# A DLRM tower on one core: the fourth block takes eight one-hot tables instead of nine, and the ending's pieces stand in another order

## The chip, the cores and the metric

The kernel runs on one core of a Trainium2 chip, in one launch. The metric is the device time of an execution in microseconds (us).

## What is computed

`ids` has 2048 rows and 26 columns, one column for each of 26 tables with rows of 128 fp32 values (1000 to 125000 rows). Row by row:

```python
e = stack([tbl_f[ids[:, f]] for f in range(26)], axis=1)      # 2048 x 26 x 128
sd = einsum('bfd,bd->bf', e, dense)                           # 26
ss = einsum('bfd,bgd->bfg', e, e); pairs = ss[:, iu, ju]      # 325, f < g
h = concatenate([dense, sd, pairs, dense], axis=1)            # 607
h = maximum(h @ W_top1 + b_top1, 0); h = maximum(h @ W_top2 + b_top2, 0)
y = h @ W_top3
```

## The kernel before

**Tiles, blocks, groups.** The 2048 rows are 16 tiles of 128 rows. Two tiles are a block (8 blocks, counted from 0 in the code; the "fourth block" is tiles 6 and 7). The MLP and the pair features work on groups of tiles, `GROUPS`: seven groups of two tiles, then two groups of one. In the ending, a, b, c are the groups 5, 6 and 7, and g is group 8, which is the last tile.

**Two ways to fetch a table row.** For each tile, 26 table rows per sample are needed. Most come by gathers on GpSimd (L489): one instruction fetches 128 rows of one table into `rows_in`, a ring of eight buffers, each for four features. TensorE transposes such a group of four into `turn_ps` (`turn`, L511), and ScalarE copies it to `vecs` (L866). TensorE's turn waits for the semaphore `landed` of the buffer, and the gather waits until TensorE has turned what lay in the buffer eight groups before. The tables of `HOT` come in the other way, by one-hot matmuls: VectorE compares a block's ids with the row numbers (`hots`, L732), and TensorE multiplies the table, kept in two parts, with the result (L528 and L530, a step being one chunk of 125 rows and two matmuls of 256 columns). Two tables are a unit; ScalarE copies a unit out of PSUM (`picked`, L843) and then to `vecs` (`place`, L881). `HOT_TABLES` says for each block how many of the list `HOT` come by one-hot: before `[8, 8, 9, 9, 9, 9, 9, 8]`. The ninth is table 6, with 1250 rows, so 10 steps. A tile with eight such tables has 18 gathers, one with nine has 17; both make five groups of turns, the last of three or of two.

**After the fetch.** For each tile TensorE makes 128 small products in four bursts of 32 (`products`, L547, each entered in the profile as more than one matmul). VectorE copies them to `gram` (L743). `rows` (L564, then copies L695 on ScalarE for the first and third fill, on VectorE for the second and fourth) and `pairs` (L576, copies L757) bring the pair features into columns. `layer1` (L591 and L595, relu L905), `layer2` (L611, relu L911) and `layer3` (L622, copy L916) are the MLP. `rows`, `pairs` and the layers share two banks `mlp_ps`, alternately, in the order in which they stand in the program. The last tile has functions of its own: `wide1` (L637 and L640), `last_rows` (L652, copies L704) and `last_pairs` (L662, copies L781).

**What sets the order.** All engines walk one list of pieces. Between two bursts of products stand pieces from `between(t, i)`: pick steps by the curve `steps_after`, turns of the next tile by `TURN_AFTER`, and what `after` has. The pick steps run ahead of the tiles, those of the fourth block stand between burst 2 of tile 2 and burst 0 of tile 4. For the last three tiles the list is written out by hand in `ending()`, which returns the pieces between the bursts (`END`) and the tail behind the last burst. Each engine does its share of a piece in the list's order, so that an order on TensorE is one on ScalarE and VectorE too.

Of the kernel before, what the change touches and what calls it, by code (L numbers as in the profile page):

```python
# [49 lines left out]
ACT_LOADS = [0, 2, 4]  # L50

HOT = [0, 7, 8, 10, 15, 22, 23, 24, 6]
HOT_TABLES = [8, 8, 9, 9, 9, 9, 9, 8]
GROUPS = [2, 2, 2, 2, 2, 2, 2, 1, 1]
KR, KR_A = 125, 112

# [12 lines left out]
def dlrm_kernel(nc, dense, ids, id_columns, tables, w1, b1, w2, b2, w3, out):  # L69
# [8 lines left out]
    CH = 3  # L78
# [4 lines left out]
    BLOCKS = TILES // BLOCK  # L83
    assert len(HOT_TABLES) == BLOCKS and max(HOT_TABLES) == NH
    chunks = [tables[f].shape[0] // KR for f in HOT]
# [6 lines left out]

    units = [(n, range(i, min(i + 2, HOT_TABLES[n]))) for n in range(BLOCKS) for i in range(0, HOT_TABLES[n], 2)]
    UNITS = len(units)
# [19 lines left out]
    for t in range(TILES):  # L114
        arrive = [0] + [f + 1 for f in range(F) if f not in HOT[:HOT_TABLES[t // BLOCK]]]
        members.append([arrive[g:g + GATHER_GROUP] for g in range(0, len(arrive), GATHER_GROUP)])
# [20 lines left out]
    def steps_after(t, i):  # L137

        b = t * BURSTS + i + 1
        if b <= RAMP:  # L140
            x = b * (PER_BLOCK + RAMP)
        else:
            x = RAMP * (RAMP + PER_BLOCK) + RAMP * (b - RAMP) * (FLAT - RAMP - PER_BLOCK) // (FLAT - RAMP)
        n, k = divmod(x + RAMP, RAMP * PER_BLOCK)
        here, then = steps_to[units_to[min(n + 1, BLOCKS)]], steps_to[units_to[min(n + 2, BLOCKS)]]
        return here + (then - here) * k // (RAMP * PER_BLOCK)
# [18 lines left out]
    layer2_of = lambda g: [("layer2", g, m) for m in range(M2)]  # L165
    layer3_of = lambda g: [("layer3", g, 0)]
    after = {(t, i): [] for t in range(TILES) for i in range(BURSTS)}
    before = {t: [] for t in range(TILES + 1)}
    late = {part: [] for part in ("layer1", "layer2", "layer3")}
    for i in range(HOT_TABLES[1], NH):  # L170
        after[0, 1 + 2 * (i - HOT_TABLES[1])] += [("table", i, 0)]
    after[2, 0] += [("w1_add", 0, 0)]
    G = len(GROUPS)
    LAST = TILES - 1
# [24 lines left out]
    def ending():  # L199

        left = [("pick", LAST - 2, s) for s in range(steps_after(LAST - 3, BURSTS - 1), STEPS)]
        taken = [0]

        def some(n):
            n = min(n, len(left) - taken[0])
            taken[0] += n
            return left[taken[0] - n:taken[0]]

        def placed(first):
            done = left[taken[0] - 1][2] + 1 if taken[0] else left[0][2] if left else STEPS  # L210
            return range(first, sum(steps_to[u + 1] <= done or not left for u in range(units_to[BLOCKS - 1], UNITS)))

        a, b, c = G - 4, G - 3, G - 2
        rows_b, pairs_b, l1_a, l2_a = rows_of(b), pairs_of(b), layer1_of(a), layer2_of(a)
        rows_c, pairs_c, l1_b, l2_b = rows_of(c), pairs_of(c), layer1_of(b), layer2_of(b)
        l1_c, l2_c = layer1_of(c), layer2_of(c)
        turn = lambda t, g: [("turn", t, g)] if g < len(members[t]) else []
        place = lambda t, which: [("place", t, which)]
        out = {(LAST - 2, i): some(2) for i in range(BURSTS - 1)}
        early = placed(0)  # L220
        x = place(LAST - 1, early) + some(1) + l1_a[:1] + rows_b[:1] + some(1) + l1_a[1:2] + rows_b[1:2]
        x += turn(LAST - 1, 0) + l1_a[2:3] + rows_b[2:3] + some(1) + l1_a[3:] + rows_b[3:] + turn(LAST - 1, 1) + some(2)
        x += l2_a[:1] + pairs_b[:1] + some(2) + turn(LAST - 1, 2) + l2_a[1:] + pairs_b[1:2] + some(2)
        x += turn(LAST - 1, 3) + layer3_of(a) + left[taken[0]:] + pairs_b[2:]
        taken[0] = len(left)
        x += place(LAST - 1, placed(len(early))) + turn(LAST - 1, 4)
        out[LAST - 2, BURSTS - 1] = x
        out[LAST - 1, 0] = place(LAST, range(UNITS - units_to[BLOCKS - 1])) + l1_b[:1]
        out[LAST - 1, 1] = l1_b[1:2]
        out[LAST - 1, 2] = l1_b[2:3]  # L230
        x = turn(LAST, 0) + l1_b[3:] + rows_c[:1] + l2_b[:1] + rows_c[1:2] + l2_b[1:] + rows_c[2:3] + turn(LAST, 1)
        x += layer3_of(b) + rows_c[3:] + turn(LAST, 2) + pairs_c + l1_c[:1] + turn(LAST, 3) + l1_c[1:3] + turn(LAST, 4)
        out[LAST - 1, BURSTS - 1] = x
        g = G - 1
        for i in range(BURSTS):
            out[LAST, i] = []
        out[LAST, 1] = l1_c[3:]
        tail = [("wide1", g, 0), ("last_rows", g, 0), ("last_rows", g, 1), ("last_copy", g, 0), ("last_copy", g, 1)]
        tail += l2_c[:1] + [("last_pairs", g, 0), ("last_pairs", g, 1), ("wide1", g, 1)] + l2_c[1:]
        tail += [("last_pairs", g, 2), ("wide1", g, 2)] + layer3_of(c) + [("wide1", g, 3)]  # L240
        return out, tail + layer2_of(g) + layer3_of(g)

    END, before[TILES] = ending()

    def between(t, i):
# [9 lines left out]
    def at_first():  # L255

        out = []
        n = steps_after(0, -1)
        table_after = {chunk_at[i] - 3 * HOT_WIDE: i for i in range(2, HOT_TABLES[1])}
        assert max(table_after) < n  # L260
# [728 lines left out]
```

How the kernel before makes its waits and increments, by code:

```python
        def wait_taken(eng, number):  # L366
            eng.wait_ge(bank_taken[number % 2], number // 2 + 1)
# [39 lines left out]
        @block.sync  # L408
# [3 lines left out]
            def load_dense(t):  # L412
                k = group_at[t]
                if k >= E_RING:
                    sp.wait_ge(turned, k - E_RING + 1)
                sp.dma_start(rows_in[:, k % E_RING, 0, :],
                             dense.rearrange("(p t) d -> t p d", t=TILES)[t]).then_inc(dense_landed[t % 2], 16)
# [1 line left out]
            def load_ids(u):  # L419
                if u >= ID_RING:
                    sp.wait_ge(hot_made, hots_to[u - ID_RING + 1])
                m = len(units[u][1])
                sp.dma_start(id_rows[:, u % ID_RING, 0:m * WIDE].rearrange("p (m n) -> p m n", m=m),
                             unit_ids(u).unsqueeze(0).to_broadcast([P, m, WIDE])
                             ).then_inc(id_rows_landed[u % ID_RING], 16)
# [4 lines left out]
            load_ids(1)  # L430
            load_table(sp, 3)
            load_ids(2)
            load_table(sp, 5)
            load_table(sp, 6)
            load_dense(1)
            load_table(sp, 7)
            load_ids(3)
            for i in range(HOT_TABLES[1], NH):
                if room_of[i] in room_of[:i]:
                    sp.wait_ge(table_lo, lows_to[1 + max(k for k in range(i) if room_of[k] == room_of[i])])
                load_table(sp, i)
            load_ids(4)
            sp.dma_start(w1_dense[:, :], w1[0:D, :]).then_inc(weights_landed, 16)
```

## Time and profile before

| | us |
|---|---|
| three timed executions | 404.27, 402.68, 394.15 |
| their median | 402.68 |
| the profiled execution | 395.93 |
| its span, first to last instruction | 394.1 |
| its mean granted TensorE clock | 0.991 of full |
| TensorE (PE) busy, matmuls | 360.9 (92%) |
| GpSimd (POOL) busy | 263.4 (67%) |
| VectorE (DVE) busy | 229.9 (58%) |
| ScalarE (ACT) busy | 183.4 (47%) |

All durations below are from the profiled execution. PE is TensorE, DVE VectorE, ACT ScalarE, POOL GpSimd, SPq the queue of SyncE. A matmul's duration reaches from its issue to its end, and matmuls overlap, so the distance of two starts is what one costs in a row of them. "issue" is time in which an engine waited for nothing that the profile shows.

### The profile page before, as it was taken

The numbers are of one execution on the slowest core, as the hardware profiler recorded it, in microseconds if no ns is written. First come the engines' busy times: TensorE is split into PE (matmuls) and PEld (weight loads), VectorE is DVE, ScalarE is ACT, GpSimd is POOL, SyncE is SP. The second block draws the span as 40 slices with busy tenths as digits, with TensorE's granted clock in tenths as the row PEclk, the third lists the DMA queues.
The fourth block names the chain that finished last, engine by engine and source line by source line (L and its number), as shares of the span: only waits on it lengthen the run. The fifth ranks groups of instructions, "written<-read, shape, count | busy, mean of one in ns | idle before, by whom it ended". The sixth has DMA issues, their size and how long they took to land.

```text
span 394.1 us, 14059 instructions
## 1 busy us (share of the span) xinstructions
PE 360.9 (92%) x6257; PEld 328.0 (83%) x6257; DVE 229.9 (58%) x329; ACT 183.4 (47%) x517; POOL 263.4 (67%) x286
## 2 busy tenths in 40 slices
PE   0857879999999999999999999999999999998876
PEld 0756869999899999999889988999899888786875
DVE  2989868998847598346744574546544752112040
ACT  3496462545234362354535462546255636435232
POOL 3777777777777777777777777777777777760000
PEclk9999999999999999999999999999999999999699
DMA  6999834535523432333324333232652221120000
GB/s 193 233 246 250 173 99 101 137 99 93 97 76 88 87 97 85 80 90 90 84 68 81 89 77 88 68 90 61 110 80 65 62 56 50 55 57 0 2 4 1
DMA packets 24635, 36.08 MB, mean 92 GB/s; under 512 B 6876, under 2 KB 18396, under 8 KB 24576
## 3 DMA queue, kind: packets, MB, share of 16 engines
q1 hardware_dynamic: 15218, 15.42, 19.8%
q0 software_dynamic: 8896, 18.24, 17.3%
q10 hardware_dynamic: 462, 1.54, 1.5%
q8 instruction: 49, 0.80, 0.8%
q14 instruction: 10, 0.08, 0.1%
HBM read 35.16 MB, written 0.01 MB: 89 GB/s over the span
## 4 chain that ended last, share of the span: by engine, by line
PE 82%; DMA 5%; DVE 5%; ACT 3%; issue 2%; SPq 1%; POOL 0%; DVEq 0%
PE pick_ps L528 17%; PE pick_ps L530 15%; PE gram_ps L547 12%; PE mlp_ps L595 10%; PE turn_ps L511 10%; PE mlp_ps L611 7%; PE mlp_ps L591 4%; DMA vecs<-tbl 4%; PE mlp_ps L576 3%; PE mlp_ps L564 3%; DVE tab_lo L720 2%; DVE hots L732 2%; DMA rows_in<-tbl,ids_sb 2%; PE mlp_ps L622 1%; PE pick_ps L640 1%
## 5 line engine op out<-in xcount | busy, mean ns | idle before, releaser
L489 POOL DMA_INDIRECT rows_in<-tbl,ids_sb x278 | 262.5, 944 | 88.9 <-issue 81.7
L732 DVE TENSOR_TENSOR hots<-id_rows,row_of 125x1024 fp32r<-125x1024 int32 (+1 forms) x151 | 171.8, 1172 | 86.1 <-PE pick_ps L530 84.9
L528 PE MATMUL pick_ps<-hots,tab_hi 125*128 125x256 f32 x578 | 160.0, 311 | 18.8 <-DVE hots L732 18.1
L530 PE MATMUL pick_ps<-hots,tab_lo 125*128 125x256 f32 x578 | 145.9, 286 | 0.0
L528 PEld LDWEIGHTS pick_ps<-hots,tab_hi 125*128 125x128 f32 x578 | 111.9, 194 | 24.7 <-issue 19.7
L530 PEld LDWEIGHTS pick_ps<-hots,tab_lo 125*128 125x128 f32 x578 | 112.4, 194 | 0.8
L866 ACT COPY vecs<-turn_ps 128x128 f32<-128x128 f32 (+3 forms) x148 | 62.3, 509 | 60.1 <-PE turn_ps L511 59.8
L547 PEld LDWEIGHTS gram_ps<-vecs 128*26 128x26 f32 x4096 | 43.1, 103 | 16.3 <-issue 4.5
L547 PE MATMUL gram_ps<-vecs 128*26 128x26 f32 x4096 | 51.9, 191 | 4.9 <-issue 1.8
L511 PE MATMUL turn_ps<-ident,rows_in 128*128 128x128 f32 x294 | 48.8, 285 | 3.6 <-issue 1.5
L595 PE MATMUL mlp_ps<-pairs_col,w_pairs 117*128 117x256 f32 (+1 forms) x192 | 45.5, 375 | 0.0
L595 PEld LDWEIGHTS mlp_ps<-pairs_col,w_pairs 117*128 117x128 f32 x192 | 36.1, 198 | 4.5
L511 PEld LDWEIGHTS turn_ps<-ident,rows_in 128*128 128x128 f32 x294 | 32.2, 141 | 4.8 <-issue 1.6
L843 ACT COPY picked<-pick_ps 128x512 f32<-128x512 f32 (+1 forms) x37 | 20.7, 560 | 27.8 <-PE pick_ps L530 27.4
L905 ACT ACTIVATE hidden<-mlp_ps,b_sb 128x256 f32<-128x256 f32 (+1 forms) x32 | 14.8, 462 | 40.6 <-PE mlp_ps L595 40.6
L611 PE MATMUL mlp_ps<-hidden,w_sb 128*128 128x256 f32 (+1 forms) x144 | 30.8, 358 | 1.2 <-ACT hidden L924 0.5
L743 DVE COPY gram<-gram_ps 128x416 f32<-128x416 f32 x32 | 18.8, 586 | 22.4 <-PE gram_ps L547 22.3
L881 ACT COPY vecs<-picked 128x128 f32<-128x128 f32 (+2 forms) x83 | 30.3, 528 | 0.1
L695 ACT COPY pairs_row<-mlp_ps 64x104 f32<-64x104 f32 (+20 forms) x128 | 26.7, 209 | 5.6 <-PE mlp_ps L564 4.3
L611 PEld LDWEIGHTS mlp_ps<-hidden,w_sb 128*128 128x128 f32 x144 | 24.0, 190 | 4.0 <-issue 0.7
L695 DVE COPY pairs_row<-mlp_ps 64x72 f32<-64x72 f32 (+9 forms) x80 | 16.3, 204 | 13.3 <-PE mlp_ps L564 12.4
L757 DVE COPY pairs_col<-mlp_ps 117x256 f32<-117x256 f32 (+1 forms) x24 | 9.7, 406 | 17.9 <-PE mlp_ps L576 17.8
(54 smaller groups left out, 173.5 us busy)
## 6 DMA issues: line engine op xcount, KB each, us to landing
id_rows<-id_columns SPq DMA_DIRECT2D x32, 256.0 KB, 5.2
rows_in<-tbl,ids_sb POOLq DMA_INDIRECT x278
rows_in<-dense SPq DMA_DIRECT2D x16, 64.0 KB
vecs<-tbl SPq DMA_DIRECT2D x2, 448.0 KB
w_pairs<-W_top SPq DMA_DIRECT2D x3, 234.0 KB
id_rows<-id_columns SPq DMA_DIRECT2D x5, 128.0 KB, 3.1
w_pairs<-tbl SPq DMA_DIRECT2D x1, 560.0 KB
hidden<-tbl SPq DMA_DIRECT2D x1, 560.0 KB
```

Of the source, the lines that this page charges most:

```text
L489: nc.gpsimd.indirect_dma_start(rows_in[:, k % E_RING, i, :], None, tables[f], bass.IndirectOffsetOnAxis(ap=ids_sb[:, t * F + f:t * F + f + ...
L511: mm = nc.tensor.transpose(turn_ps[:, i * P:(i + 1) * P], rows_in[:, k % E_RING, i, :], ident[:, :])
L528: nc.tensor.matmul(out, tab_hi[0:KR, chunk_at[i] + c, :], hots[0:KR, a % HOT_RING, k, :], start=(c == 0), stop=False)
L530: mm = nc.tensor.matmul(out, tab_lo[0:KR, chunk_at[i] + c, :], hots[0:KR, a % HOT_RING, k, :], start=False, stop=(c == chunks[i] - 1))
L547: mm = nc.tensor.matmul(gram_ps[h][QUAD * j:QUAD * j + C, q * C:(q + 1) * C], flat[:, s * V + 1:(s + 1) * V], flat[:, s * V:s * V + C], st ...
L595: mm = nc.tensor.matmul(mlp_ps[b][:, 0:n], w1_pairs[0:PC, c, m * P:(m + 1) * P], pairs_col[0:PC, c, 0:GROUPS[g], :, :].rearrange("p k j q ...
L611: mm = nc.tensor.matmul(mlp_ps[b][:, 0:n], w2_sb[:, k, m * P:(m + 1) * P], h1[:, k, hid(g):hid(g) + n], start=(k == 0), stop=(k == M1 - 1))
L695: op = copy(pairs_row[0:w, :, first_pair[f]:first_pair[f] + C - f], src[:, :, f:C])
L732: nc.vector.tensor_tensor(hots[0:KR, a % HOT_RING, 0:w, :], id_rows[0:KR, u % ID_RING, at:at + WIDE].unsqueeze(1).to_broadcast([KR, w, WIDE]),
L843: nc.scalar.copy(picked[:, n % PICK_RING, a:b + 1:max(1, b - a), :], pick_ps[u % 2][:, 0:len(pair) * WIDE].rearrange("p (m n) -> p m n", n ...
L866: op = nc.scalar.copy(slot[:, :, pos:pos + n], turn_ps[:, i * P:(i + n) * P].rearrange("p (v s) -> p s v", v=n))
L881: op = nc.scalar.copy(slot_vecs(t)[:, :, pos:pos + m], picked[:, n % PICK_RING, at:at + m, k * P:(k + 1) * P].rearrange("p v s -> p s v"))
```

## The change

`HOT_TABLES` gives the fourth block eight tables, so that table 6 is gathered for tiles 6 and 7. The planner follows: 568 steps instead of 578, 36 units instead of 37, 280 gathers instead of 278. In `ending()`, pieces of the last tiles change places.

```diff
-HOT_TABLES = [8, 8, 9, 9, 9, 9, 9, 8]
+HOT_TABLES = [8, 8, 9, 8, 9, 9, 9, 8]
...
-        x += turn(LAST - 1, 3) + layer3_of(a) + left[taken[0]:] + pairs_b[2:]
+        x += turn(LAST - 1, 3) + layer3_of(a) + left[taken[0]:]
         taken[0] = len(left)
-        x += place(LAST - 1, placed(len(early))) + turn(LAST - 1, 4)
+        x += place(LAST - 1, placed(len(early))) + turn(LAST - 1, 4) + pairs_b[2:]
...
-        x = turn(LAST, 0) + l1_b[3:] + rows_c[:1] + l2_b[:1] + rows_c[1:2] + l2_b[1:] + rows_c[2:3] + turn(LAST, 1)
-        x += layer3_of(b) + rows_c[3:] + turn(LAST, 2) + pairs_c + l1_c[:1] + turn(LAST, 3) + l1_c[1:3] + turn(LAST, 4)
+        x = l1_b[3:] + turn(LAST, 0) + rows_c[:1] + l2_b[:1] + rows_c[1:2] + turn(LAST, 1) + l2_b[1:] + rows_c[2:]
+        x += turn(LAST, 2) + layer3_of(b) + pairs_c + turn(LAST, 3) + l1_c[:2] + turn(LAST, 4) + l1_c[2:3]
...
-        tail += l2_c[:1] + [("last_pairs", g, 0), ("last_pairs", g, 1), ("wide1", g, 1)] + l2_c[1:]
-        tail += [("last_pairs", g, 2), ("wide1", g, 2)] + layer3_of(c) + [("wide1", g, 3)]
-        return out, tail + layer2_of(g) + layer3_of(g)
+        tail += l2_c[:1] + [("last_pairs", g, 0), ("last_pairs", g, 1)] + l2_c[1:] + [("last_pairs", g, 2)]
+        tail += [("wide1", g, part) for part in range(1, CH + 1)]
+        return out, tail + layer3_of(c) + layer2_of(g) + layer3_of(g)
```

GpSimd's whole list, the end of it (L477 makes row numbers at the start, L489 is the gathers):

```order
 L477 IOTA row_of_i 128x8
 L477 IOTA row_of_i 128x10
-L489 DMA rows_in<-tbl,ids_sb 128x128 x278
+L489 DMA rows_in<-tbl,ids_sb 128x128 x280
 L276 UNCONDITIONAL_BRANCH
```

Two gathers more stand in the list, one in tile 6 and one in tile 7, and everything behind them comes two places later.

TensorE between the last burst of tile 14 and the first layer-1 pieces of group c, before (L511 turns of tile 15, L591 and L595 layer 1, L564 fills of `rows`, L611 layer 2, L622 layer 3):

```order
L511 MATMUL turn_ps<-ident,rows_in 128x128 x4
L591 MATMUL mlp_ps<-dense_col,w_dense 128x256
L595 MATMUL mlp_ps<-pairs_col,w_pairs 128x256 x3
L564 MATMUL mlp_ps<-ident,gram 128x128 x2
L611 MATMUL mlp_ps<-hidden,w_sb 128x256 x4
L564 MATMUL mlp_ps<-ident,gram 128x128 x2
L611 MATMUL mlp_ps<-hidden,w_sb 128x256 x4
L564 MATMUL mlp_ps<-ident,gram 128x128 x2
L511 MATMUL turn_ps<-ident,rows_in 128x128 x4
L622 MATMUL mlp_ps<-w_sb,hidden 128x1 x4
L564 MATMUL mlp_ps<-ident,gram 64x128
L511 MATMUL turn_ps<-ident,rows_in 128x128 x4
```

and now, from the layer-1 piece on:

```order
L591 MATMUL mlp_ps<-dense_col,w_dense 128x256
L595 MATMUL mlp_ps<-pairs_col,w_pairs 128x256 x3
L511 MATMUL turn_ps<-ident,rows_in 128x128 x4
L564 MATMUL mlp_ps<-ident,gram 128x128 x2
L611 MATMUL mlp_ps<-hidden,w_sb 128x256 x4
L564 MATMUL mlp_ps<-ident,gram 128x128 x2
L511 MATMUL turn_ps<-ident,rows_in 128x128 x4
L611 MATMUL mlp_ps<-hidden,w_sb 128x256 x4
L564 MATMUL mlp_ps<-ident,gram 128x128 x2
L564 MATMUL mlp_ps<-ident,gram 64x128
L511 MATMUL turn_ps<-ident,rows_in 128x128 x4
L622 MATMUL mlp_ps<-w_sb,hidden 128x1 x4
```

The first turn went behind the layer-1 piece, the second ahead of the second layer 2, the last fill ahead of the third turn, and the layer 3 behind it.

TensorE's tail (L662 `last_pairs`, L640 `wide1`, L611 and L622 layers 2 and 3 of groups c and g):

```order
 L662 MATMUL turn_ps<-ident,pairs_row 117x32 x4
 L662 MATMUL gram_ps<-ident,pairs_row 117x32 x4
-L640 MATMUL pick_ps<-pairs_col,w_pairs 128x128 x4
 L611 MATMUL mlp_ps<-hidden,w_sb 128x128 x4
 L662 MATMUL gram_ps<-ident,pairs_row 117x32 x4
-L640 MATMUL pick_ps<-pairs_col,w_pairs 128x128 x4
+L640 MATMUL pick_ps<-pairs_col,w_pairs 128x128 x12
 L622 MATMUL mlp_ps<-w_sb,hidden 128x1 x2
-L640 MATMUL pick_ps<-pairs_col,w_pairs 128x128 x4
 L611 MATMUL mlp_ps<-hidden,w_sb 128x128 x8
 L622 MATMUL mlp_ps<-w_sb,hidden 128x1 x2
```

The three pieces of L640 stand in a row now, behind all of `last_pairs`, and the layer 3 of group c stands between them and the layer 2 of the last group.

## Rows read from the trace of the kernel before

**Rows 1.** The page: 40 slices, costliest groups (busy, mean ns, idle before), DMA issues
```profile
PE   0857879999999999999999999999999999998876
...
POOL 3777777777777777777777777777777777760000
...
L489 POOL DMA_INDIRECT rows_in<-tbl,ids_sb x278 | 262.5, 944 | 88.9 <-issue 81.7
L732 DVE TENSOR_TENSOR hots<-id_rows,row_of 125x1024 fp32r<-125x1024 int32 (+1 forms) x151 | 171.8, 1172 | 86.1 <-PE pick_ps L530 84.9
...
id_rows<-id_columns SPq DMA_DIRECT2D x32, 256.0 KB, 5.2
```

**Rows 2.** Timeline of POOL, 280 to 315 us: start, us, instruction, idle before
```profile
303.43 0.95 POOL L489 DMA_INDIRECT rows_in<-tbl,ids_sb  x1 [0.30 <-issue]
304.68 0.94 POOL L489 DMA_INDIRECT rows_in<-tbl,ids_sb  x1 [0.30 <-issue]
```

**Rows 3.** The chain that ended last, 85 to 110 us: start, us, what
```profile
90.95 0.12 PE pick_ps L528
...
91.91 0.45 PE turn_ps L511 x4
...
94.94 6.02 DMA rows_in<-tbl,ids_sb
```

**Rows 4.** Timeline of PE, 85 to 125 and 305 to 394 us
```profile
101.01 0.55 PE L511 MATMUL turn_ps<-ident,rows_in 128*128 128x128 f32 x3 [0.56 <-DMA rows_in<-tbl,ids_sb]
...
309.42 0.66 PE L511 MATMUL turn_ps<-ident,rows_in 128*128 128x128 f32 x4
```

**Rows 5.** Timeline of PE, 340 to 394 us, brackets: idle before and releaser
```profile
342.66 0.55 PE L511 MATMUL turn_ps<-ident,rows_in 128*128 128x128 f32 x3
344.03 0.98 PE L547 MATMUL gram_ps<-vecs 128*26 128x26 f32 x64 [0.82 <-ACT vecs L866]
...
353.02 0.66 PE L511 MATMUL turn_ps<-ident,rows_in 128*128 128x128 f32 x4
...
355.98 1.99 PE L611 MATMUL mlp_ps<-hidden,w_sb 128*128 128x256 f32 x8 [0.34 <-ACT hidden L905]
...
358.53 1.99 PE L611 MATMUL mlp_ps<-hidden,w_sb 128*128 128x256 f32 x8 [0.32 <-ACT hidden L911]
...
363.40 0.63 PE L511 MATMUL turn_ps<-ident,rows_in 128*128 128x128 f32 x4 [0.64 <-ACT vecs L866]
...
366.65 0.77 PE L591 MATMUL mlp_ps<-dense_col,w_dense 128*128 128x128 f32 x2 [0.43 <-DVE pairs_col L757]
...
373.30 1.27 PE L547 MATMUL gram_ps<-vecs 128*26 128x26 f32 x128 [0.82 <-ACT vecs L866]
...
383.00 1.16 PE L640 MATMUL pick_ps<-pairs_col,w_pairs 117*128 117x128 f32 x8 [1.04 <-DVE pairs_col L781]
...
386.50 0.50 PE L622 MATMUL mlp_ps<-w_sb,hidden 128*128 128x1 f32 x4
...
388.55 2.02 PE L611 MATMUL mlp_ps<-hidden,w_sb 128*128 128x128 f32 x16 [0.55 <-ACT hidden L924]
```

**Rows 6.** DMA of 300 to 312 us: busy tenths of 40 slices
```profile
DMA  5100620052002500350007000600491004400330
```

**Rows 7.** Timeline of ACT, 305 to 394 us
```profile
353.93 0.80 ACT L866 COPY vecs<-turn_ps 128x128 f32<-128x128 f32 x2
...
355.82 1.89 ACT L695 COPY pairs_row<-mlp_ps 32x104 f32<-32x104 f32 x8
```

**Rows 8.** Windows of 5 us: busy (x) of each engine, granted clock, DMA, GB/s
```profile
355.00:360.00 5.00, 4.33 (x21) 3.25 (x21) 1.66 (x8) 2.66 (x10) 0.00 (x0) 1.00 0.00 0
360.00:365.00 5.00, 4.11 (x29) 3.38 (x28) 0.64 (x4) 3.24 (x13) 0.00 (x0) 0.93 0.00 0
365.00:370.00 5.00, 4.57 (x23) 4.46 (x23) 0.58 (x2) 0.78 (x2) 0.00 (x0) 0.50 0.01 3
370.00:375.00 5.00, 4.18 (x149) 3.90 (x149) 0.38 (x1) 1.68 (x5) 0.00 (x0) 0.89 0.00 0
```

## The prediction

> **What bounds the kernel now.** I began with the page's forty slices and costliest groups [rows 1]. The reader is to see two engines without a pause: TensorE stands at 9 tenths from the seventh slice to the thirty-sixth, and GpSimd at 7 tenths from the second to the thirty-sixth. GpSimd's 7 is not a 7 in truth. Its one long group, 278 gathers, has 262.5 us of busy time and 88.9 us of idle time before it, of which 81.7 is "issue", the fixed gap between two instructions; 262.5 + 88.9 = 351 us is all it does until it stops near 353 us. VectorE, by contrast, waits for TensorE (84.9 us before the one-hot compares), so it is no bound. Next I read both engines as timelines and set them side by side. On GpSimd one gather starts 1.25 us after the other (303.43, 304.68) [rows 2], and I found the same pitch in every stretch that I looked at, whatever TensorE did. So GpSimd has a timetable of its own, and TensorE has another. They touch where TensorE transposes a group of gathered rows: that must wait for the group's last gather. In before they touch twice for real, at 94.94 and 101.01 us; the chain of waits through 101 us runs over a gather that took 6.02 us from its start [rows 3]. From there TensorE falls behind GpSimd and the distance widens, then it narrows again. The tightest place behind 101 us is the transposes for tile 13, group 3: last gather started at 304.68, transposed at 309.42 [rows 2, 4], 4.74 us after the start. That place decides this forecast. The last stretch, from 353 us, is a chain of small steps over TensorE, ScalarE and VectorE, with gaps that the timeline names [rows 5].
>
> **Part 1, table 6 leaves the fourth block: TensorE.** 1250 rows are 10 chunks of 125, and each chunk is two matmuls. Their mean of some 0.3 us is latency; on the chain one follows the other at 0.12 us [rows 3]. 10 x 2 x 0.12 = 2.40 us go. Tiles 6 and 7 each get one more transpose. Four of them take 0.45 us on the chain [rows 3], so 2 x 0.11 = 0.22 us come. Net -2.2 us of TensorE's own work. The planner gives the ten steps to the bursts after product burst 2 of tile 2, so all of it falls behind the wait at 101.01 and is had by about 133 us. Three compares on VectorE, one copy out of PSUM on ScalarE and one load of ids on SyncE's queue go too; these engines wait for TensorE, so I take nothing for them. Were they the cover of something, it would be below 0.4 us (a compare is 1.17 us on an engine with 84.9 us of such waits).
>
> **Part 1: GpSimd.** 278 gathers become 280. At 1.25 us each, everything after tile 7 is 2.5 us later on a timetable that never pauses. So the distance between the two shrinks by 2.2 + 2.5 = 4.7 us. Take tile 13, group 3: the last gather will start at 304.68 + 2.50 = 307.18. What lies between that start and the transpose at the least? No row shows it for an idle queue. From below: in 300 to 312 us the DMA digits (0.3 us each) show a burst of 1 or 2 digits for each gather [rows 6], and the one that I take for 304.68 is over at about 306.6, 1.9 us after its start, to which the semaphore must be added. From above: 6.02 us, as at 101 us [rows 3], while loads of id rows (256 KB, 5.2 us each [rows 1]) were under way. I take 2.6 us, near the lower end, since in this stretch only gathers and one 64 KB load run. That gives 309.8. TensorE alone would be there at 309.42 - 2.2 = 307.2. It waits, and goes on at 309.8, **0.4 us later than before**. So the 2.2 us are not only lost, there is a small debit: the bounds for this term are -0.3 (1.9 us) and +3.8 (6.02 us). After this nothing binds: group 4's two gathers land by 309.68 + 2.6 = 312.3, and are wanted at 313.4; tile 14's 18 gathers follow at 1.25 us and are all issued by 334, while their last transposes stand at 342.66 [rows 5]. The remaining picks and the fill of the eighth block are the same instructions.
>
> **Part 2, the order of the ending, up to 353 us.** The last pair transposes of group b now come behind the last turn of tile 14. TensorE waited there for ScalarE (0.82 us up to 344.03 [rows 5]), which first empties the picks. What stands before the wait is the same work in another order: 0.
>
> **Part 2, 353 to 373 us.** Worked on before's clock. The layer-1 piece runs 353.0 to 354.8, then the transposes of tile 15 to 355.3; the first fill goes to 355.7, and the 0.34 us before L611 at 355.98 are gone. But ScalarE now empties in another order: relu (to 355.4), tile 15's first copies (0.80 us [rows 7] and 0.27 for the dense one), and only then the fill's eight copies of 1.89 us [rows 7], so to 358.4 instead of 357.7. The second fill, which TensorE could now begin at 357.5, needs the bank that the first one fills (the banks alternate, and layer 2 has the other), so it goes at 358.4, 0.9 us of new wait. From here: second fill and turn to 359.5, layer 2 to 361.3 (its 0.32 us gap is gone), third fill to 361.6, a wait for ScalarE's relu, fourth fill and turn to 362.9, layer 3 behind the third fill's copies (1.5 us) at 363.5 to 364.5. The pair transposes start at 364.5 in place of 363.96: +0.5. Then the new place of the turns covers the 0.43 us before 366.65, and the 0.82 us before 373.30 is covered by a layer-1 piece, short of 0.3 us of copying. Sum: -0.4 us at the products of tile 15; the bounds are +0.6 (the ScalarE delay kept, the covers short) and -2.0 (all five gaps of 355.98, 358.53, 363.40, 366.65 and 373.30, 2.55 us, nearly gone).
>
> **Part 2, the tail.** Before: L640 waits 1.04 us for VectorE (383.00), and the short layer 3 stands at 386.50 in the row, 0.37 us, ahead of the last L640. Now the second L611 fills the first gap and the short layer 3 stands in the gap of 0.55 us before 388.55, which is there in any case while the relu runs. The last four pair transposes need ScalarE's last copy (382.8), and are reached at 382.9. -1.04 - 0.37 = -1.4 us, with bounds of -0.8 and -1.6.
>
> **Sum.** +0.4 - 0.4 - 1.4 = -1.4 us. The profiled execution took 395.93 us, of which 394.1 are the span and 1.8 lie around it; so 394.5 us. That execution is 6.75 us under the median of the three timed ones (402.68; the lowest was 394.15). They stand at two levels, 394 to 396 and 402 to 404, and one trace cannot say what makes the second. Two of four executions are on each. I forecast on the level that I can see; on the other the same change would give about 401.
>
> **A rule against the trace.** The row: the turn at 101.01 came 6.02 us after the last gather's start, while rows of ids were loading, and the chain shows nothing else [rows 3]. The Trainium skill, "DMA: Bandwidth & Descriptors", SWDGE vs HWDGE vs iDMA, says that each DMA engine takes turns between the queue fed by GpSimd and the ones fed by SyncE. By that rule a gather beside an id load is late again wherever the two meet. That is the third rival below; it doesn't touch the sum, since the last id load is over by then.
>
> **Rivals.** (a) *The gathers do not bind.* If gathers land faster than I take it and the id loads that slow them no longer meet them, TensorE keeps most of its 2.2 us: 395.93 - 1.8 - 2.2 = 391.9. Against it stand the 4.74 us of [rows 2, 4]. (b) *The clock.* The granted clock was 0.93, 0.50 and 0.89 in the 5 us windows from 360, 365 and 370 us [rows 8]: 0.7 + 5.0 + 1.1 = 6.8 us at 1.2 GHz, behind a stretch in which TensorE was busy for 4.33 and 4.11 of 5 us. If the closer order keeps it at 2.4 GHz, half of that, 3.4 us, is gained: 391.1. The Trainium skill, "TensorE: Matmul & The Clock Gate", Part 1, has the clock follow how busy TensorE was just before; the row agrees. Against it: the new order has gaps of its own there. (c) *Slower.* A load of ids or dense rows falls beside the gathers of tile 13, and the last of group 3 takes 6.02 us, not 2.6: TensorE goes on 3.8 us later than before, and with -0.4 - 1.4 the run takes 397.9. It is slower from the point where that gather takes over 4.0 us. For it: VectorE releases the id loads earlier now by up to 2.2 us while gathers come 2.5 us later, so what met before needs not meet now, and the reverse. (d) *The new order of the ending loses on ScalarE what it saves,* +0.4 + 0.6 - 0.8 = +0.2: 396.1, no change.
>
> **How the numbers follow.** Forecast 0.45, (a) 0.15, (b) 0.10, (c) 0.18, (d) 0.12. The likeliest has a range of its own from 393.0 to 395.8. Over the cases it goes from 391 to 398; the second level of the runs, if it carries the median, adds 401 and a little. I give 391.0 to 402.5. About 2% is what a measurement of this kernel can tell from no change, its own runs being 2.5% apart. No case alone is over 2% from 395.93 (387.9 or 403.9). Faster by over 2% needs (a) and (b) together, or a median on the other level than before's 402.68, as 394.5 against it is 2.0%: 0.15. Slower by over 2%: 0.04. Same: 0.81.
>
> **What would show it.** GpSimd's group x280 with its end near 355.5. L528 and L530 x568. A new row on TensorE, L511 waiting for the gathers' DMA, near 308 us, of about 2.5 us in one or in a few pieces from 280 us on; if it isn't there, (a) is right, and the term +0.4 wrong. If its piece in tile 13 ends later than 310.5, (c). In the tail no idle time before L640, and the last L611 13.9 us behind the first product of tile 15 (before 388.55 - 373.30 = 15.25). If the granted clock has no dip behind 360 us, (b). A fill on TensorE that waits about 0.9 us for ScalarE's L695 shows the ending's debit.

## The result and the profile after

The changed kernel took 392.74 us in the median of 14 runs (391.15 to 395.6), the kernel before 399.69 us in the median of 14 (394.15 to 404.75). Compared with executions disturbed in neither, the ratio is 0.9897, with a 95% interval of 0.987 to 0.9924: about 4 us faster, clear of noise, and under the 2% at which it would be called faster. The forecast was 394.5 us. The profiled execution took 393.58 us (span 391.9), where that of before took 395.93: 2.35 us less, of the same sign as the 1.4 us of the forecast, and somewhat more.

The page of the changed kernel, against [rows 1]:

```profile
PE   0777879999999999999999999999999999998986
...
POOL 3777777777777777777777777777777777772000
PEclk9989978999999999999999999999999999999699
...
L489 POOL DMA_INDIRECT rows_in<-tbl,ids_sb x280 | 264.6, 945 | 89.6 <-issue 82.9
...
L528 PE MATMUL pick_ps<-hots,tab_hi 125*128 125x256 f32 x568 | 159.4, 314 | 17.2 <-DVE hots L732 16.9
```

Two gathers more, and GpSimd's work is 264.6 + 89.6 = 354.2 us, 2.8 more than before: its timetable still has no pause. What the reader should also see is the line PEclk. In this execution the clock was already down twice in the first 61 us, which before's execution was not; TensorE got to tile 2 2.6 us later (85.39 against 82.76), and yet was on time later on. Next, GpSimd and TensorE at tile 13, in the timelines, against [rows 2, 4]:

```profile
306.17 0.94 POOL L489 DMA_INDIRECT rows_in<-tbl,ids_sb  x1 [0.30 <-issue]
307.42 0.95 POOL L489 DMA_INDIRECT rows_in<-tbl,ids_sb  x1 [0.30 <-issue]
```
```profile
310.04 0.66 PE L511 MATMUL turn_ps<-ident,rows_in 128*128 128x128 f32 x4 [0.31 <-DMA rows_in<-tbl,ids_sb]
```

The last gather of the group starts at 307.42 (forecast 307.18), and TensorE's transpose, which had not waited before, now waits for it and goes on at 310.04 (forecast 309.8; before 309.42). The chain that ended last says the same: from 268.69 to 308 us it now runs over GpSimd's gathers, one after the other, and ends in this landing:

```profile
306.17 0.94 POOL rows_in L489
307.42 2.38 DMA rows_in<-tbl,ids_sb
```

The ending, on TensorE's timeline, against [rows 5]:

```profile
344.42 0.95 PE L547 MATMUL gram_ps<-vecs 128*26 128x26 f32 x64 [0.92 <-ACT vecs L866]
...
352.69 0.73 PE L547 MATMUL gram_ps<-vecs 128*26 128x26 f32 x64
...
358.66 0.44 PE L564 MATMUL mlp_ps<-ident,gram 128*128 128x128 f32 x2 [0.75 <-ACT pairs_row L695]
...
361.83 0.30 PE L564 MATMUL mlp_ps<-ident,gram 128*64 128x128 f32 x1 [0.35 <-ACT hidden L911]
...
363.19 1.05 PE L622 MATMUL mlp_ps<-w_sb,hidden 128*128 128x1 f32 x8 [0.63 <-ACT pairs_row L695]
364.18 2.14 PE L576 MATMUL mlp_ps<-ident,pairs_row 32*117 32x32 f32 x12
...
372.33 1.27 PE L547 MATMUL gram_ps<-vecs 128*26 128x26 f32 x128
...
383.03 2.94 PE L640 MATMUL pick_ps<-pairs_col,w_pairs 117*128 117x128 f32 x24
385.81 0.50 PE L622 MATMUL mlp_ps<-w_sb,hidden 128*128 128x1 f32 x4
386.52 2.02 PE L611 MATMUL mlp_ps<-hidden,w_sb 128*128 128x128 f32 x16 [0.21 <-ACT hidden L924]
```

The three gaps of the middle are new and stand where the forecast put them: 0.75 us for ScalarE's first fill (0.9 expected), 0.35 for its relu, 0.63 for its third fill. Behind 364.18 there is no gap up to 372.33; before there were two, 0.43 and 0.82 us. L640 is one row without idle time ahead of it, and the short L622 stands in the relu's gap.

From these rows the 2.2 us of span are: +0.4 us at the last product burst of tile 14 (352.69 against 352.3), -1.3 us from there to the first product of tile 15 (19.64 against 20.98 us), -1.2 us behind it (19.6 against 20.8 us). They do not explain why the medians lie 7 us apart. Twelve experiments were made, first of all for that.

### The profile page after: what moved, and what is told of

It is laid out like the page before. It is cut to its first block, busy times and chain, and to the rows that moved or that the text cites. A ratio compares the mean times of both kernels' runs of the same rounds, so it can differ in the third digit from the quotient of the medians.

```text
span 391.9 us, 14013 instructions
## 1 busy us (share of the span) xinstructions
PE 361.8 (92%) x6239; PEld 329.2 (84%) x6239; DVE 227.2 (58%) x326; ACT 182.3 (46%) x512; POOL 265.4 (68%) x288
## 3 DMA queue, kind: packets, MB, share of 16 engines
q0 software_dynamic: 8960, 18.37, 18.3%
## 4 chain that ended last, share of the span: by engine, by line
PE 76%; POOL 7%; issue 5%; DMA 4%; ACT 4%; DVE 3%; SPq 1%; DVEq 0%
PE pick_ps L528 16%; PE pick_ps L530 14%; PE gram_ps L547 11%; PE mlp_ps L595 9%; PE turn_ps L511 9%; POOL rows_in L489 7%; PE mlp_ps L611 6%; DMA vecs<-tbl 3%; PE mlp_ps L591 3%; PE mlp_ps L576 3%; PE mlp_ps L564 2%; DVE tab_lo L720 1%; PE mlp_ps L622 1%; DVE hots L732 1%; ACT tab_hi L827 1%
## 5 line engine op out<-in xcount | busy, mean ns | idle before, releaser
L489 POOL DMA_INDIRECT rows_in<-tbl,ids_sb x280 | 264.6, 945 | 89.6 <-issue 82.9
L732 DVE TENSOR_TENSOR hots<-id_rows,row_of 125x1024 fp32r<-125x1024 int32 (+1 forms) x148 | 169.2, 1174 | 91.5 <-PE pick_ps L530 88.0
L547 PEld LDWEIGHTS gram_ps<-vecs 128*26 128x26 f32 x4096 | 44.1, 103 | 16.7 <-issue 5.8
L547 PE MATMUL gram_ps<-vecs 128*26 128x26 f32 x4096 | 53.1, 191 | 5.1 <-issue 2.7
L511 PE MATMUL turn_ps<-ident,rows_in 128*128 128x128 f32 x296 | 49.8, 288 | 3.1 <-issue 2.1
L595 PE MATMUL mlp_ps<-pairs_col,w_pairs 117*128 117x256 f32 (+1 forms) x192 | 45.5, 375 | 0.0
L595 PEld LDWEIGHTS mlp_ps<-pairs_col,w_pairs 117*128 117x128 f32 x192 | 36.1, 199 | 4.5
L511 PEld LDWEIGHTS turn_ps<-ident,rows_in 128*128 128x128 f32 x296 | 33.0, 143 | 4.2 <-issue 1.6
L611 PE MATMUL mlp_ps<-hidden,w_sb 128*128 128x256 f32 (+1 forms) x144 | 30.8, 358 | 0.2 <-ACT hidden L924 0.2
L611 PEld LDWEIGHTS mlp_ps<-hidden,w_sb 128*128 128x128 f32 x144 | 24.0, 190 | 2.6 <-issue 0.3
L864 ACT COPY dense_col<-turn_ps 128x128 f32<-128x128 f32 x16 | 4.2, 266 | 40.1 <-PE turn_ps L511 40.1
```

The costliest lines, as they stand in the source:

```text
L489: nc.gpsimd.indirect_dma_start(rows_in[:, k % E_RING, i, :], None, tables[f], bass.IndirectOffsetOnAxis(ap=ids_sb[:, t * F + f:t * F + f + ...
L511: mm = nc.tensor.transpose(turn_ps[:, i * P:(i + 1) * P], rows_in[:, k % E_RING, i, :], ident[:, :])
L547: mm = nc.tensor.matmul(gram_ps[h][QUAD * j:QUAD * j + C, q * C:(q + 1) * C], flat[:, s * V + 1:(s + 1) * V], flat[:, s * V:s * V + C], st ...
L595: mm = nc.tensor.matmul(mlp_ps[b][:, 0:n], w1_pairs[0:PC, c, m * P:(m + 1) * P], pairs_col[0:PC, c, 0:GROUPS[g], :, :].rearrange("p k j q ...
L611: mm = nc.tensor.matmul(mlp_ps[b][:, 0:n], w2_sb[:, k, m * P:(m + 1) * P], h1[:, k, hid(g):hid(g) + n], start=(k == 0), stop=(k == M1 - 1))
L732: nc.vector.tensor_tensor(hots[0:KR, a % HOT_RING, 0:w, :], id_rows[0:KR, u % ID_RING, at:at + WIDE].unsqueeze(1).to_broadcast([KR, w, WIDE]),
```

## The experiments

Each is timed beside fresh runs of the kernel before. With each run comes its mean granted clock; that is what the second reading rests on. Beside the twelve experiments the kernel before ran 93 times (with e0), from 393.8 to 408.2 us, median 399.2. The experiments ran on three chips (e0 to e3, e4 to e7, e8 to e11), so that two of them from different groups are safer to compare by their ratios to before than by their medians.

**e0, the kernel before, unchanged.** No edit.

> The kernel before, unchanged, as a control: ratio 1.00 within 0.5%. What it is for: each of its runs comes with its mean granted clock. The fourteen timed runs of before lie between 394.2 and 404.8 us, those of the changed kernel between 391.2 and 395.6. Theory C (the clock): the runs above 400 us have a mean clock of 0.97 or less, 0.02 below the others, for 8 us of difference. Theory N (something other than the clock): the clock is the same, 0.98 to 0.99, in runs of 395 and of 402 us.

Measured: 399.99 us (396.98 to 408.17), ratio 1.0014 (0.9971 to 1.0057). The five runs above 401 us have clocks of 0.959, 0.965, 0.967, 0.955 and 0.960, the others 0.964 to 0.987. So theory C holds for the top of the spread in e0. The profile taken was one of these long ones (span 400.9, clock 0.959), and shows the place. Windows of 5 us, against [rows 8] (stretch and its length; busy us of TensorE, its weight loads, VectorE, ScalarE and GpSimd; granted clock; DMA share, GB/s), and TensorE's tail:

```profile
375.00:380.00 5.00, 3.90 (x230) 3.38 (x218) 1.18 (x2) 0.37 (x1) 0.00 (x0) 1.00 0.01 3
380.00:385.00 5.00, 3.96 (x36) 3.73 (x35) 3.04 (x14) 3.12 (x15) 0.00 (x0) 1.00 0.03 5
385.00:390.00 5.00, 5.00 (x27) 4.71 (x25) 0.29 (x1) 0.37 (x1) 0.00 (x0) 0.54 0.00 0
390.00:395.00 5.00, 4.45 (x21) 4.18 (x20) 0.61 (x2) 0.79 (x3) 0.00 (x0) 0.50 0.00 0
```
```profile
384.33 1.16 PE L640 MATMUL pick_ps<-pairs_col,w_pairs 117*128 117x128 f32 x8 [1.04 <-DVE pairs_col L781]
...
390.58 2.06 PE L640 MATMUL pick_ps<-pairs_col,w_pairs 117*128 117x128 f32 x8
393.18 3.75 PE L611 MATMUL mlp_ps<-hidden,w_sb 128*128 128x128 f32 x16 [0.55 <-ACT hidden L924]
```

From 385 us to the end the granted clock is at its lower level, 1.2 GHz, right behind ten microseconds in which TensorE was busy for 3.90 and 3.96 of 5. The same instructions take 2.06 for 1.16 us and 3.75 for 2.02. The stretch from tile 15's first product to the end took 26.4 us, where it took 20.8 in the execution on which the forecast rested. That is the larger part of what I had called the second level and could not name. What it does not show is why the clock fell in this execution: the profile on which the forecast rested has the same gap of 1.04 us and is busy for 4.05 and 3.96 of 5 us in the windows from 375 and 380 us, e4's for 3.78 and 3.96, and in both the clock stayed at 1.00.

**e1, the tables only** (the first line of the diff; the ending stays).

> Only the number of one-hot tables, ending as before. Theory G (the gathers' timetable sets TensorE's at tile 13, as predicted): +0.4 us against a run of before without early loss, and up to -2.2 us where TensorE was late anyway by 2 us or more, since then the gathers don't bind; so between -0.5% and +0.1% in the fast runs. On TensorE an L511 waits for the gathers' DMA near 308 us. Rival A (the gathers don't bind): -2.2 us, -0.55%, no such wait. Rival S (the ninth table in the fourth block is what makes before's runs spread): its runs lie within 5 us of each other, as the changed kernel's do.

Measured: 399.45 us, ratio 1.004 (0.9989 to 1.0092), against 400.35 for before: a little above theory G's range, which the interval still includes, and no gain that could be told from nothing. Three of twelve runs at a clock of 0.964 or less, and its profile has the slow tail (26.3 us) too. Rival S falls. The profile's timeline shows the wait at its place and ending at its time (309.8 us forecast), with 0.80 us where 2.5 were expected:

```profile
307.21 0.94 POOL L489 DMA_INDIRECT rows_in<-tbl,ids_sb  x1 [0.31 <-issue]
```
```profile
309.76 0.66 PE L511 MATMUL turn_ps<-ident,rows_in 128*128 128x128 f32 x4 [0.80 <-DMA rows_in<-tbl,ids_sb]
```

**e2, the ending only** (all of the diff but its first line).

> Only the order of the ending, nine tables as before. Theory G: the ending's own two terms, -0.4 and -1.4, so -1.8 us, -0.45%, and in its profile L640 without idle time before it. Rival A gives the same. Rival E (the old ending is what makes before's runs spread, for instance by a longer stretch at the half clock behind 360 us): -1.5% to -2% in the medians, and its runs within 5 us of each other.

Measured: 394.09 us (393.31 to 394.78, six runs), ratio 0.9879 (0.9828 to 0.993). The whole change has 0.9897 (0.987 to 0.9924), so as far as these runs tell the ending has all of the gain, and rival E is right about the medians: 6.3 us, no run with a clock below 0.977. Its tail took 19.6 us, its middle 18.3 us, with the clock down for only 3.4 us in it (0.80 and 0.85 in the windows from 365 and 370 us: 1.0 + 0.75 us of clock lost). This dip lasts 3.4 us in some profiles and 6.8 in others, in either order: with 6.8 us the middle took 20.9 to 21.1 us in the old order (before, e0, e3, e10, e11) and 19.6 to 19.7 in the new (the changed kernel, e4, e6), with 3.4 us 19.7 and 20.0 in the old (e1, e5) and 18.3 in the new (e2, e7, e8, e9).

**e3, the tail only.**

```diff
-        tail += l2_c[:1] + [("last_pairs", g, 0), ("last_pairs", g, 1), ("wide1", g, 1)] + l2_c[1:]
-        tail += [("last_pairs", g, 2), ("wide1", g, 2)] + layer3_of(c) + [("wide1", g, 3)]
-        return out, tail + layer2_of(g) + layer3_of(g)
+        tail += l2_c[:1] + [("last_pairs", g, 0), ("last_pairs", g, 1)] + l2_c[1:] + [("last_pairs", g, 2)]
+        tail += [("wide1", g, part) for part in range(1, CH + 1)]
+        return out, tail + layer3_of(c) + layer2_of(g) + layer3_of(g)
```

> Only the tail behind the last product burst in the new order, the rest as before. My sum: -1.4 us (-0.35%), with L640 in one row of 24 records and the short L622 ahead of the last long L611. If the saving is the whole ending's, the stretch from 353 to 373 us gave nothing; if it is about -1.0 us, then the layer 3 that went into the relu's gap was not covered.

Measured: 396.08 us (393.7 to 399.86), ratio 0.9922 (0.9885 to 0.9958), 4.3 us under before in the medians, and no run above 401 us in twelve. The tail took 19.5 us, -1.3 from 20.8: my sum. The profile is one of the longer runs (span 398.1) with a good clock in the tail, and shows a second cause of spread, much earlier; TensorE's timeline, and windows:

```profile
97.01 1.12 PE L511 MATMUL turn_ps<-ident,rows_in 128*128 128x128 f32 x4 [3.62 <-DMA rows_in<-tbl,ids_sb]
```
```profile
90.00:95.00 5.00, 3.39 (x87) 3.15 (x85) 4.55 (x8) 3.57 (x12) 3.78 (x5) 1.00 0.63 99
95.00:100.00 5.00, 2.99 (x12) 2.55 (x13) 0.42 (x1) 0.65 (x1) 3.78 (x5) 0.70 0.76 128
100.00:105.00 5.00, 5.00 (x72) 4.78 (x70) 3.38 (x3) 0.37 (x1) 3.78 (x5) 0.62 0.22 56
```

A gather of tile 3, for which TensorE had waited 0.27 us in before's profile, held it for 3.62 us here, beside loads of ids, and behind the wait the clock fell (0.70, 0.62) in the midst of dense work.

**e4, the middle only** (new order up to the last product burst, old tail).

> The new order up to the last product burst, the old tail, nine tables in the fourth block. Theory T (it is the old tail that falls to the half clock from about 385 us on in a part of the executions, 5 to 6 us each): runs spread over 395 to 404 us as before's do, a median of 398 to 400, and the lowest clock among its runs at 0.965 or less. Rival M (the stretch from 353 to 373 us leaves TensorE so idle that the clock falls later): with that stretch tighter the tail stays at full clock, runs within 3 us of each other, median 394 to 396.

Measured: 397.54 us (395.31 to 404.06), ratio 0.9971 (0.9931 to 1.0012). Three of twelve runs above 401 us, two of them at clocks of 0.963 and 0.964. Theory T holds but for its median, which is 0.5 us under the range, and rival M falls: the top of the spread goes with the old tail. In its profile the middle took 19.66 us with the clock down as long as in before: -1.3 us.

**e5, before with its gap filled.**

```diff
                 else:
+                    for _ in range(4 if part == 1 else 0):
+                        nc.tensor.matmul(pick_ps[0][:, 2 * P:3 * P], w2_sb[:, 0, 0:P], w2_sb[:, 0, 0:P],
+                                         start=False, stop=False)
                     pe.wait_ge(last_pairs_taken, part)
```

> The kernel before with four matmuls of 128 columns more, of weights with weights, into PSUM that nobody reads, in the 1.04 us in which TensorE waits for VectorE ahead of L640; nothing else is changed. They take 1.0 us and end where the wait ended. Theory T with idle time as its cause: the tail keeps 2.4 GHz, so the median falls from 400.4 to 395 or 396 although there is more work, and the lowest clocks are gone. Rival: if the idle us is not the cause but the small transposes and the order, the median stays at 399.5 to 401 us. If the fill costs its own time in every run, +0.1 to +1.0 us on the fastest runs.

Measured: 398.98 us (396.02 to 403.38), ratio 1.0026 (0.9993 to 1.0059). The median did not fall to 396, so the expectation failed. The fill stands where it should, and no idle time is left ahead of the first L640 (at 381.58, 9.60 us behind tile 15's first product, before 9.70):

```profile
380.47 1.16 PE L635 MATMUL pick_ps<-w_sb 128*128 128x128 f32 x8
```

The fastest run is that of before (396.02, 396.04), so the fill cost nothing. One run of twelve is at 0.968 or less (0.968, 403.38 us), against 9 of the 29 runs of before beside it. That points the way of T and does not prove it; this run is inconclusive, and the long one shows that filling the gap with other work is not enough in every execution.

**e6, two gathers more still.** `HOT_TABLES = [8, 8, 9, 8, 8, 9, 9, 8]` in the changed kernel.

> The changed kernel with eight tables in the fifth block as well: ten more steps go (-2.4 us on TensorE, +0.2 for two transposes) and two more gathers come (+2.5 us on GpSimd). Theory G (GpSimd's timetable sets tile 13): the last gather of group 3 starts at 309.7 instead of 307.2, TensorE goes on at 312.3, 2.5 us later than in the changed kernel: +2.5 us, so about 395.2 in the median, with waits of L511 for the gathers' DMA of 4 to 5 us in sum in its profile. Rival A (the gathers bind little): -2.2 us, about 390.5.

Measured: 397.68 us (394.78 to 402.19), ratio 0.9975 (0.9938 to 1.0012), on ten steps less of TensorE's work. That is 5 us more than the changed kernel by the medians, 3 us by the ratios. The sign is G's, the size as forecast (2.5 us) or up to twice that. The profile has 9.8 us of waits for gathers in six places, the longest in the timeline here:

```profile
294.95 1.11 PE L511 MATMUL turn_ps<-ident,rows_in 128*128 128x128 f32 x4 [5.27 <-DMA rows_in<-tbl,ids_sb]
295.86 1.06 PE L591 MATMUL mlp_ps<-dense_col,w_dense 128*128 128x256 f32 x2
296.71 2.77 PE L595 MATMUL mlp_ps<-pairs_col,w_pairs 117*128 117x256 f32 x6
```

That is the mechanism of the forecast's rival (c), a tile earlier: one late gather (beside id loads) holds TensorE for 5.27 us, and then L595 takes 2.77 us for 1.46: the clock fell for 6.8 us. Such a wait can cost more than its length, by what runs at the lower clock behind it; behind the wait of 2.61 us at 229.25 us in the same profile the clock did not fall.

**e7, the two gathers left out.** The edit skips the gathers of feature 6 in tiles 6 and 7 of the changed kernel, and counts the semaphores accordingly; the features of table 6 in these tiles are what the ring held.

> The changed kernel without the two gathers of table 6 in tiles 6 and 7: their rows in the ring stay what they were, so the features of table 6 for these two tiles are left out of the computation; the transposes are done. It gives GpSimd its old timetable back. Theory G: TensorE's 2.2 us are kept as far as they were cut, so tile 13, group 3 is transposed without a wait. Against the changed kernel that is -0.3 to -2.3 us, by how late TensorE is anyhow: -1.3 us in the median, about 391.4, and -2 us on the fastest runs. Rival A: no difference within 0.3 us.

Measured: 391.7 us (390.45 to 393.17, six runs), 1.0 us under the changed kernel's 392.74, near the 1.3 us that G has for the median. The ratio is 0.9839 (0.9794 to 0.9883), against 0.9897 (0.987 to 0.9924): 2.3 us, with intervals that overlap. So the sign is G's, and the size is open. Without any wait for gathers TensorE transposes tile 13, group 3 at 308.44, 1.0 us earlier than before's 309.42. But it had come to tile 2 1.7 us later than in before's profile (84.42 against 82.76), and six of the twenty matmuls that are gone stand in tile 2. From tile 2's first product to this transpose it took 224.0 us, before 225.8 without its waits for gathers: 1.8 us less, where the forecast has 2.2. Tile 3 to 4 went down from 27.2 to 25.5 us, as the steps say, but tiles 5 and 6 together went up from 40.1 to 41.3 us, most of it by a stall that before does not have. It stands in four of the five kernels with eight tables in the fourth block (0.46 us in e1, 0.72 in the changed kernel, 0.89 in e9, 1.11 in e7, none in e6) and is put down to "issue"; here in the changed kernel, with the DMA queue that loads instructions, in 172.9 to 174.1 us (packets, MB, share of the 16 engines):

```profile
173.63 0.97 PE L547 MATMUL gram_ps<-vecs 128*26 128x26 f32 x64
175.32 0.55 PE L511 MATMUL turn_ps<-ident,rows_in 128*128 128x128 f32 x3 [0.72 <-issue]
```
```profile
q8 instruction: 1, 0.02, 4.9%
```

This load of 16 KB, the first since 161.7 us, lands at 174.0 us, and TensorE goes on 1.3 us behind it. Over all fourteen profiles TensorE has 54 gaps of more than 0.25 us that are put down to "issue", and 52 of them, those of tile 5 and of tile 15 among them, end 1.2 to 1.6 us behind the landing of such a load, of which there are 49 or 50 in an execution. (The other two are the 0.43 us ahead of L591, a wait for VectorE in most profiles.) So TensorE had most likely run out of instructions there. No run varied it.

**e8, eight tables in the seventh block instead of the fourth.** `HOT_TABLES = [8, 8, 9, 9, 9, 9, 8, 8]`.

> The changed kernel, but the seventh block (tiles 12 and 13) has the eight tables and the fourth keeps nine: the same 568 steps and 280 gathers, only their place differs. Theory G: up to tile 13, group 3 only one of the two gathers has been added (the other belongs to group 4), so its last gather starts 1.25 us earlier than in the changed kernel, and TensorE's ten steps are all gone before it. TensorE goes on at about 308.5 instead of 309.8: -1.3 us against the changed kernel, 391.4 in the median. Rival A (the place of the gathers doesn't matter): the same as the changed kernel within 0.3 us.

Measured: 394.36 us (392.47 to 398.47, six runs), against 393.1 us for the changed kernel beside it (e9). On TensorE's own timetable the theory is met: tile 13, group 3 is transposed at 308.15 us, with a wait of 0.39 us for its gather (310.04 in the changed kernel). The time is not: it isn't faster. Its profile is one of the two long runs (span 396.6), and although it has the new tail, the tail took 26.4 us:

```profile
372.51 1.23 PE L547 MATMUL gram_ps<-vecs 128*26 128x26 f32 x124
375.64 0.29 PE L547 MATMUL gram_ps<-vecs 128*26 128x26 f32 x4 [1.90 <-issue]
...
386.23 4.40 PE L640 MATMUL pick_ps<-pairs_col,w_pairs 117*128 117x128 f32 x24
```
```profile
370.00:375.00 5.00, 3.74 (x263) 3.35 (x262) 0.59 (x1) 0.90 (x3) 0.00 (x0) 1.00 0.01 3
375.00:380.00 5.00, 4.36 (x23) 3.85 (x23) 1.34 (x5) 0.77 (x4) 0.00 (x0) 0.57 0.00 0
380.00:385.00 5.00, 5.00 (x24) 4.71 (x23) 2.39 (x11) 2.34 (x12) 0.00 (x0) 0.50 0.02 3
385.00:390.00 5.00, 5.00 (x26) 4.71 (x26) 0.29 (x1) 0.37 (x1) 0.00 (x0) 0.57 0.00 0
```

A stall of the same kind as e7's, 1.90 us, which ends 1.5 us behind the landing of an instruction load, and the clock fell behind it (1.41 us at this place in the changed kernel's profile, and no fall). It was back at 389.3 us only, behind 13.6 us of work without a gap. So the new tail is not safe by itself.

**e9, the changed kernel again.** No edit.

> The changed kernel again, beside the others of this call on one chip: 392.7 us in the median, no run with a mean clock of 0.968 or less; ratio 0.98 to 0.99 against the runs of before.

Measured: 393.1 us (391.58 to 394.8), ratio 0.9894 (0.9851 to 0.9937), lowest clock 0.982: as expected.

**e10 and e11, the tail in two parts, each on the kernel before.** The first moves layer 2 into the gap, the second layer 3 into the relu's gap:

```diff
-        tail += l2_c[:1] + [("last_pairs", g, 0), ("last_pairs", g, 1), ("wide1", g, 1)] + l2_c[1:]
+        tail += l2_c[:1] + [("last_pairs", g, 0), ("last_pairs", g, 1)] + l2_c[1:] + [("wide1", g, 1)]
```
```diff
-        tail += [("last_pairs", g, 2), ("wide1", g, 2)] + layer3_of(c) + [("wide1", g, 3)]
+        tail += [("last_pairs", g, 2), ("wide1", g, 2)] + [("wide1", g, 3)] + layer3_of(c)
```

> The kernel before, with one piece of the tail moved: the second layer 2 of group c stands ahead of the first L640, where TensorE waits 1.04 us for VectorE; the three L640 pieces and the layer 3 stay interleaved as they were. My sum: -1.0 us on the tail at full clock (20.8 to 19.8 us). Theory T2 (the idle time ahead of L640 lets the clock fall from 384 us on): no run at 0.968 or less among twelve, where before has had 20 in 70; median 396.5. Rival (the interleaved small pieces do it): three or four such runs at 402 us and more, median 398.

> The kernel before, with only the layer 3 of group c moved behind the last L640, into the 0.55 us in which the relu runs. My sum: -0.37 us on the tail at full clock. Theory T2: the idle us ahead of L640 stays, so three or four of twelve runs are at a clock of 0.968 or less and at 402 us and more; median 397.5 to 399.5. Rival: none of them is, median 396.5.

Measured, e10: 396.41 us (394.23 to 398.31), ratio 0.9969 (0.9936 to 1.0001), lowest clock 0.977, none of twelve above 401. Its tail took 19.9 us, -0.9. e11: 398.84 us (395.54 to 403.65), ratio 1.0006 (0.9962 to 1.0049), four of twelve above 401; their clocks, 0.970 to 0.974, are not at 0.968 or less, so that the number I had set was missed by a little and the sign was met. Its tail took 20.8 us, as before's, since the "issue" stall in tile 15 was longer in this execution (1.40 against 0.95 us); behind it the sum of -0.4 is there. With layer 2 in the microsecond ahead of L640 twelve runs have none above 401 us, before has 6 of 23 beside them; with the other gap filled there are four of twelve. The counts are small.

## Why the prediction was right, point by point

**GpSimd's timetable, +2.5 us from tile 8 on: right.** The last gather of tile 13's group 3 starts 2.74 us later in the profile of the changed kernel, 2.53 us later in e1, 2.09 us later in e9; its group has 280 and no pause.

**TensorE's 2.2 us of its own: too large.** Counted from tile 2's first product to the transpose at tile 13, without the waits for gathers, 225.8 us in before became 225.1 in e1, 224.9 in e9, 224.3 in the changed kernel and 224.0 in e7: 0.7 to 1.8 us. The steps themselves are gone at their price, but the "issue" stall of 0.5 to 1.1 us appears in tile 5. The term was mis-sized because the sum of durations took the rest of the program to run as it had. The stall ends behind an instruction load each time; which load comes late seems to depend on how the program's instructions lie, since e6, with ten steps less again, has no stall there. That was not tried.

**TensorE goes on at 309.8 us at tile 13: right,** 309.76 in e1, 309.41 in e9 and 310.04 in the changed kernel's profile. TensorE went on 2.6 us behind the start of the gather, as I took it. The wait, 2.5 us expected, was 0.80 us in e1, 0.89 in e9 and 0.31 in the changed kernel, since TensorE had gained less than 2.2 us and, in the last of these executions, had lost time to the clock in the first 61 us. A bound of this kind doesn't add to such losses, it absorbs them. That is part of why the changed kernel and before's profile differ by 0.6 us here after differing by 2.6 us at tile 2; before had also waited 0.8 us for gathers in tile 2, and the changed kernel had not. That the gathers took back what the steps had given is shown by e1 (1.004, 0.9989 to 1.0092), whose interval leaves out a gain of 2.2 us; e2, with the ratio of the whole change and without the table row, agrees.

**Up to 353 us, 0: right** (a wait of 0.92 us for ScalarE where there had been 0.82).

**353 to 373 us, -0.4: too small.** 19.64 us against 20.98, and 19.66 in e4, each at the same length of lower clock: -1.3 us. To the pair transposes it took 11.49 us against 11.64, -0.15 where I had +0.5 for the order on ScalarE; and behind them -1.2 us, where I had -0.9 for the two covered gaps. The new gaps were found in their places and nearly at their sizes. Most of the error is in one step between them: the second fill and the turn behind it, which I took as 1.1 us (358.4 to 359.5), took 0.71 (358.66 to 359.37).

**The tail, -1.4: right** at full clock, 19.6 against 20.8 us, 19.5 in e3. That is -1.2 to -1.3 us with a longer "issue" stall in it (1.41 and 1.22 us against 0.95).

**Sum: -1.4 forecast, -2.2 in the span of the like executions.** The likeliest case was the one that came, and the sum was short by the 0.9 us of the middle. That the median of 392.74 us lies within 2 us of the forecast of 394.5 is in part luck. The forecast started from one short execution of before, 395.93 us, and put the same change on a second level at about 401; the 7 us between the medians it did not have.

**The runs' two levels: left open in the forecast, and they hold most of what the medians show.** The runs of before fill the whole range from 393.8 to 408.2 us, so that levels is too strong a word: the 24 of the 93 with a clock of 0.968 or less have a median of 404.3 us, the others of 397.9. Rival (b) was the clock, but at the wrong place. I had it that the dip at 365 us might go; it stayed (0.97, 0.50, 0.85 in the windows from 360 us in the changed kernel). What went was another dip, which the profile that I had did not contain: the old tail falls to 1.2 GHz from about 385 us on in part of its executions, and then costs 5.6 us. Kernels with the old order ahead of L640 have 34 of 93 runs (before), 2 of 12 (e1), 3 of 12 (e4) and 4 of 12 (e11) above 401 us, and e5, with its fill, has 2 of 12; those with layer 2 in the gap have none of 56 (the changed kernel, e2, e3, e8, e9, e10: 14 + 6 + 12 + 6 + 6 + 12), and 1 of 12 in e6, whose waits are elsewhere. The bound of 401 us favours kernels that are 1 to 2 us shorter anyway, but the clocks say the same of most: 0.968 or less in 24 of before's 93 runs, 3 of e1's 12 and 2 of e4's 12, and in none of the 42 experiment runs with layer 2 in the gap. That bound isn't sharp: e8's profile has the slow tail at 0.969, another of its runs stands at 0.969, and e11 has four at 0.969 or 0.970; and 12 of before's 34 runs above 401 us have clocks of 0.969 to 0.983, so that the clock doesn't account for all long runs. The ending is thus worth 6 us in the medians and about 2.5 in a like pair of executions. The Trainium skill, "TensorE: Matmul & The Clock Gate", Part 1, has the clock follow how busy TensorE has been; the rows of e0, e3, e6 and e8 agree, each with a fall in or right behind a stretch with idle time in it. They do not say when it falls: the profile of before that the forecast had, e4's and e11's have the same gap ahead of L640 and no fall. That this gap has a part in e0's fall is made likely by e10 against e11, with none and four of twelve above 401 us, and by e3 with none of twelve; whether it is the idle time or the order of the small pieces is left open by e5, which fills the gap without changing the order and still has a run of 403.38 us at 0.968.

**Rival (c), the late gather, exists:** 3.62 us in e3, 5.27 us in e6, and 2.71 us at 96.8 us in e11, also with a stretch at half clock behind it. In the changed kernel it showed at tile 13 in neither profile. It may be behind the part of the spread that is left at good clocks (before has runs up to 403 us at 0.978); e3's profile is one such run, and the share of all of them is open.

Of the kernels that compute everything none beats the changed one. e8 frees the timetable at tile 13 and met the slower clock in two of its six runs (0.969); whether its clock falls oftener than the changed kernel's can't be said from so few.

## What to carry to other kernels

When two engines run without a pause, put their timetables side by side and look for the place where they nearly touch: work moved from one to the other is worth nothing behind that place, and what it should bring must be had ahead of it. And if the runs of a kernel spread, get the clock of each run and a profile of a long one before pricing anything at its end: in part of the executions here the last ten microseconds and more ran at 1.2 instead of 2.4 GHz, and an order that left no idle microsecond ahead of them made that rarer. When a gap is put down to "issue", look at the queue that loads instructions.

## What the hardware showed that I had not expected

A gather issued on GpSimd landed 2.4 us after its start with no load of ids beside it (the changed kernel, 307.42, with one load of 64 KB under way), and up to 6.3 us after it (e6, 288.62 in the chain that ended last) beside one from SyncE's queue. A wait of 3.6 or 5.3 us for it came each time with 6.8 us at half clock in otherwise dense work. In e8 the clock was back only after 13.6 us of work without a gap, and in the same kernel's dip at 365 us after 3.4 us. And a stall put down to "issue", 0.5 to 1.1 us in tile 5 of four kernels and 0.85 to 1.9 us in tile 15 of all, ends 1.3 to 1.5 us behind the landing of a 16 KB load of instructions.
